# Windowed attention with a spectral feed-forward: two engine loops written out as straight code

### What is the reference?

```python
def attn(x):
    q, k, v = (heads(x @ W + b) for W, b in ((Wq, bq), (Wk, bk), (Wv, bv)))
    scores = einsum('bqhd,bkhd->bhqk', q, k) * 16 ** -0.5
    scores = where(allowed, scores, -inf)   # |i - j| <= 64, or i == 0, or j == 0
    return einsum('bhqk,bkhd->bqhd', softmax(scores), v).reshape(B, S, D) @ Wo + bo

def ffn(x):                                 # w is complex, with few columns that are not zero
    return real(ifft(fft(x) @ w)) + bias

x = x + layernorm(attn(layernorm(x)))
x = x + layernorm(ffn(layernorm(x)))
```

### What does the change do?

Both helpers lose their loop. `chunks` now calls the body of stage 1 eight times with constant numbers, and `bodies` calls the slots of all four bodies of stage 2 with constant numbers. The bodies, their order and the computation stay the same.

```diff
-    def chunks(eng, body, tail=1):
-
-        with eng.Fori(0, PAIRS - tail) as i:
-            for par in range(2):
-                body(i * 2 + par, par, i, False)
-        for pair in range(PAIRS - tail, PAIRS):
-            for par in range(2):
-                body(pair * 2 + par, par, pair, pair == PAIRS - 1)
+    def chunks(body):
+
+        for c in range(N1):
+            body(c, c % 2, c // 2, c >= N1 - 2)
...
-        chunks(act, body, tail=3)
+        chunks(body)
...
-    def bodies(eng, step):
-
-
-        for slot in range(SLOTS):
-            step(slot, 0, True, False)
-        with eng.Fori(1, BODIES - 1) as i:
-            for slot in range(SLOTS):
-                step(slot, i, False, False)
-        for slot in range(SLOTS + S_OUT + 1):
-            step(slot, BODIES - 1, False, True)
+    def bodies(step):
+
+        for i in range(BODIES):
+            last = i == BODIES - 1
+            for slot in range(SLOTS + (S_OUT + 1 if last else 0)):
+                step(slot, i, i == 0, last)
...
-        bodies(pe, step)
+        bodies(step)
```

More of the change, by code:

```diff
@@ L327, in _ @@
         sp.wait_ge(s["pads_out"], 16 * 4)
-        chunks(sp, body)
+        chunks(body)
         sp.wait_ge(s["consts_in"], 16 * 10)
@@ L420, in _ @@
         dve.wait_ge(s["ones_set"], 1)
-        chunks(dve, body)
+        chunks(body)
     @block.gpsimd
@@ L445, in _ @@
         rstd(0)
-        chunks(pool, body)
+        chunks(body)
     @block.scalar
@@ L543, in _ @@
             op.then_inc(s["rows_done"], 1)
-        chunks(pe, body)
+        chunks(body)
 def stage2(nc, own, b):
@@ L762, in _ @@
         stage1_stored(sp, b)
-        bodies(sp, step)
+        bodies(step)
         sp.wait_ge(out_st[0], 16 * (NT // 2 + 2))
@@ L1073, in _ @@
         stage1_stored(dve, b)
-        bodies(dve, step)
+        bodies(step)
     @block.scalar
@@ L1135, in _ @@
         act.wait_ge(s["eps_set"], 2)
-        bodies(act, step)
+        bodies(step)
     @block.gpsimd
@@ L1181, in _ @@
             nc.gpsimd.memset(tile[:, :, D:D + 1], (EPS * D) ** 0.5).then_inc(s["eps_set"], 1)
-        bodies(pool, step)
+        bodies(step)
 _INS = ["L0_attn_x", "L0_attn_Wq", "L0_attn_bq", "L0_attn_Wk", "L0_attn_bk", "L0_attn_Wv", "L0_attn_bv",
```

### Where does the old version spend its time?

How to read it: one execution, slowest core, us unless ns; L and a number is a source line. 1 busy time by engine, 2 the same in 40 slices (tenths; PEclk the granted TensorE clock), 3 DMA queues, 4 the chain that set the end, 5 groups by cost and what they waited for, 6 DMA issues and landing times.

```text
span 491.1 us, 15738 instructions
## 1 busy us (share of the span) xinstructions
PE 435.9 (89%) x5610; PEld 285.2 (58%) x5610; DVE 359.6 (73%) x757; ACT 263.4 (54%) x614; POOL 290.2 (59%) x426
## 2 busy tenths in 40 slices
PE   2889999798556949999999999799999999999984
PEld 2655555564323626666666666456666666677752
DVE  7688776575686446988978878577887888985654
ACT  1255555554001526666667666457666666678732
POOL 6024544243200536777787777557787778779933
PEclk9999999899776879999999999999999999999997
DMA  7617899987799591869769669493986967318200
GB/s 222 162 46 223 251 235 304 309 243 211 194 193 180 106 160 50 144 142 185 139 133 175 158 138 169 127 168 86 177 157 142 176 113 143 118 58 258 71 23 33
DMA packets 86088, 77.61 MB, mean 158 GB/s; under 512 B 8835, under 2 KB 82948, under 8 KB 86020
## 3 DMA queue, kind: packets, MB, share of 16 engines
q1 hardware_dynamic: 80164, 70.73, 64.5%
q10 hardware_dynamic: 5856, 5.94, 6.1%
HBM read 54.81 MB, written 21.57 MB: 156 GB/s over the span
## 4 chain that ended last, share of the span: by engine, by line
PE 57%; POOL 5%; issue 5%; DVE 4%; DMA 2%; ACT 0%; POOLq 0%; SPq 0%; DVEq 0%; ACTq 0%
PE psV L826 13%; PE psB L813 13%; PE psA L783 7%; PE psY L904 6%; PE psY L864 5%; PE psA L790 3%; PE psT L871 3%; DMA q_st<-shiftT 2%; PE psX L879 2%; POOL prob L1165 2%; PE psX L854 2%; POOL rs L1143 2%; POOL prob L1169 2%; PE psX L915 1%; DVE nmax L933 1%
## 5 line engine op out<-in xcount | busy, mean ns | idle before, releaser
L1097 ACT ACTIVATE prob<-psB 128x512 f32<-128x512 f32 x256 | 139.0, 595 | 98.4 <-PE psB L813 98.0
L933 DVE TENSOR_REDUCE nmax<-psA 128x4 f32<-128x768 f32 x120 | 114.3, 953 | 45.2 <-PE psA L790 44.1
L1165 POOL TENSOR_SCALAR_AFFINE_SELECT prob<-prob 128x512 f32<-128x512 f32 x128 | 84.3, 659 | 92.4 <-ACT prob L1097 91.0
L826 PE MATMUL psV<-prob,v_st 128*17 128x128 f32 x2048 | 83.4, 280 | 8.6 <-POOL prob L1169 7.3
L1169 POOL TENSOR_SCALAR_AFFINE_SELECT prob<-prob 128x512 f32<-128x512 f32 x128 | 87.0, 680 | 0.0
L813 PE MATMUL psB<-q_st,k_st 113*128 113x128 bf16 (+1 forms) x1024 | 81.5, 224 | 4.4 <-DMA q_st<-shiftT 3.6
L813 PEld LDWEIGHTS psB<-q_st,k_st 113*128 113x128 bf16 (+1 forms) x1024 | 60.4, 99 | 24.9 <-issue 17.0
L434 POOL TENSOR_TENSOR part<-left,part 128x1024 bf16<-128x1024 f32 x16 | 34.0, 2127 | 50.2 <-DVE part L361 50.2
L1143 POOL TENSOR_TENSOR rs<-ss,minus_half 128x1 f32<-128x1 f32 x99 | 53.7, 553 | 14.0 <-DVE ss L1044 12.2
L783 PE MATMUL psA<-k_st,q_st 49*64 49x192 bf16 x960 | 45.3, 264 | 16.9 <-PEq L147 7.0
L826 PEld LDWEIGHTS psV<-prob,v_st 128*17 128x17 f32 x2048 | 45.8, 97 | 23.7 <-POOL prob L1169 7.7
(11 more groups left out here) (150 smaller groups left out, 671.8 us busy)
## 6 DMA issues: line engine op xcount, KB each, us to landing
k_st<-k_parts SPq DMA_DIRECT2D x26, 288.0 KB
v_st<-v_rows SPq DMA_DIRECT2D x16, 408.0 KB, 6.6
q_parts<-part SPq DMA_DIRECT2D x16, 384.0 KB, 3.7
k_parts<-part SPq DMA_DIRECT2D x8, 768.0 KB, 3.8
q_st<-q_parts SPq DMA_DIRECT2D x26, 192.0 KB
k_st<-k_parts SPq DMA_DIRECT2D x26, 192.0 KB
v_rows<-vrow SPq DMA_DIRECT2D x8, 544.0 KB, 5.5
xin<-in_L_attn_x SPq DMA_DIRECT2D x33, 128.0 KB, 4.0
```

The costliest lines, as they stand in the source:

```text
L826: op = nc.tensor.matmul(b["psV"][32 * hq:32 * hq + DV, g * P:g * P + P], v_st[:, r, j + t, 4 * g + hq, :], prob[:, g, hq, t, :], start=(t ...
L933: nc.vector.tensor_reduce(out=nmax[:, fp, j, :].rearrange("p (a h) -> p a h", a=2)[:, :, 2 * g:2 * g + 2], in_=psum[:, :, 0:2 * AW].rearra ...
L1097: nc.scalar.activation(prob[:, g, 2 * (u % 2):2 * (u % 2) + 2, :, :].rearrange("p h t n -> p (h t n)"), b["psB"][u % 2][:, :], ACT.Exp).th ...
L1165: nc.gpsimd.affine_select(out=prob[:, g, :, 0, :], in_=prob[:, g, :, 0, :], pattern=[[0, 4], [-1, P]], compare_op=ALU.is_ge, fill=0.0, bas ...
```

### How fast was the old version?

| | before |
|---|---|
| time, median of 3 | 497.01 us (492.07 to 497.57) |
| the profiled execution's own time | 492.86 us |
| its span | 491.1 us |
| TensorE matmul busy | 435.9 us (89%) |
| VectorE busy | 359.6 us (73%) |
| GpSimd busy | 290.2 us (59%) |
| ScalarE busy | 263.4 us (54%) |
| chain that ended last | TensorE 57%, GpSimd 5%, issue 5%, VectorE 4%, DMA 2% |
| instruction queues | 47 and 21 packets, 0.77 and 0.17 MB |

### Faster or slower?

The kernel now needs 1.8% less time.

The changed kernel takes 487.28 us (484.83 to 490.57, 10 runs) against 496.43 us before (492.07 to 500.89, 10 runs): a ratio of 0.9822, with a 95% interval of 0.9785 to 0.9859. It is faster by 1.8%, about 9 us.

A forecast was written before the change was run, and what follows sets the result against it. The prediction took TensorE to bound the kernel where the change acts. From 497.01 us it took 5.1 us for stage 2's loop turn and 0.9 us for stage 1, giving 491.0 us, with a range of 484 to 499 us.

The forecast's parts named there:

- The turn of the loop, 5.1 us: Stage 2, between second and third body: removing TensorE's 3.04 us gap and the slower matmuls behind it saves 5.1 us.
- Registers in addresses and thresholds cost no time on the path: Stage 2's looped bodies: working out addresses and thresholds in registers adds no time, as tiles keep 9.57 us.
- The looped bodies keep the same pace: Stage 2: looped bodies pass a 128-row tile in 9.57 us like the straight first body; only the turn costs.
- Stage 1, 0.9 us: Stage 1: straight SyncE code may issue the transfer behind VectorE's 3.84 us input-block wait earlier, saving an estimated 0.9 us.
- The sum: Whole kernel: 497.01 us less 5.1 us for the turn and 0.9 us for stage 1 gives 491.0 us.
- The way to the other side: Third body or stage 1: one more instruction stop gives about 498 us, two 504; slower by over 1% had 0.18.

### Why was the prediction right, and where it was off?

The kernel became faster by 9.15 us, as forecast in direction; 491 us was forecast and 487.28 us measured, inside the range of 484 to 499 us. The main cause is TensorE's loop in stage 2; nothing else of the change shows a cost: with that loop put back alone the kernel took 496.60 us, as before (496.43), and with that loop alone written out it took 486.22 us, as after (487.28). At the loop's turn, and at some places elsewhere, TensorE's code is not there when it is wanted. Three things show that it is code: when the branch at the end of the loop was announced ahead of time, the stop at the loop's head fell from 2.86 to 0.29 us; each of the 41 stops of TensorE in stage 2 without a releaser, in ten traces, ends 1.2 to 2.1 us behind a 16,384-byte packet of the instruction queue; and the 35 of them that are not at the loop's head stand at the borders of code blocks, multiples of 256 instructions apart.

- **The turn of the loop, 5.1 us** (a gap of 3.0 us between the second and third body, and slower matmuls behind it, which straight code would remove). The mechanism was right and the size too small. The first trace of the kernel before, an execution of 492.86 us, has a stop of 3.04 us and slower matmuls behind it, and the tile across the turn loses 5.1 us. In a typical execution of 496.66 us it loses 6.5 us, and in the kernel with only this loop 8.4 us, in two stops of 2.86 and 3.18 us. The second came behind the loop's 14th matmul, where a block of code ends: the next packet started only at 318.34 us, and TensorE had run dry at 318.22. With the loop's head moved to the start of a 256-instruction block that second stop was gone in both traces. The slower matmuls are the clock: 0.50 to 0.59 of full speed was granted in the 2.6 to 3 us behind the stops, where TensorE had stood still, and the same 16 matmuls took 1.06 us at 0.50 and 0.63 us at 1.00. This part does not always come: in one trace with the head moved the clock stayed at 1.00 behind a stop of 2.89 us, and the tile lost 3.0 us.
- **"Registers in addresses and thresholds cost no time on the path."** Right as far as the spread shows: the two bodies written out with registers, no turn, took 488.45 us, 1.2 us over straight code.
- **"The looped bodies keep the same pace", and so cost nothing but the turn.** This is the step that failed. Most tiles do keep 9.35 or 9.57 us, and the forecast went by those. Others in and just behind the looped bodies took 9.7 to 10.7 us, with stops of 0.3 to 1.1 us, all but one of them in the middle of a group of matmuls, where no wait stands. In the first trace of before these tiles cost 3.9 us more than after, in the second 3.0 us. Their stops too end behind packets of code. That they belong to the loop is not shown: with TensorE's loop put back alone the one such stop away from the turn, 0.63 us, was in the straight first body.
- **Stage 1, 0.9 us.** This did not come. VectorE's wait for the input block was 3.84 us before and 4.22 us after, and TensorE began the chunk behind it at 92.61 us before and 93.08 us after. SyncE's loop was not what made that transfer late.
- **The sum.** 5.1 + 0.9 = 6.0 us were forecast; in the typical trace it is 6.5 + 3.0 + 0.0 = 9.5 us. The turn's loss differs from one execution to the next (5.1 and 6.5 us in the two traces of before), and the forecast took that of one.
- **The way to the other side: straight code held up by its own instructions.** It went the other way. GpSimd's stop in the first body stayed (7.32 us before, 7.03 after) and no new one came. Nor does the trace show that stop as one for code: in the trace of before the last packet of the other engines' instruction queue ended at 170.76 us, and GpSimd went on only at 178.08; what it waited for stays open. TensorE's stops for code fell from 6.13 and 5.45 us in the two traces of before to 0.2 us, and were 0.9 and 1.4 us in the two other programs in which TensorE makes no turn. About as much code is read either way: 47 packets of TensorE's queue before, 45 after, since the looped body was read again in its second pass.

In numbers: the code came in packets of 16,384 bytes, the stops away from the loop's head lie at borders 256 instructions apart, and an unannounced turn had a stop of 2.86 to 3.19 us. In straight code the stops at the borders sum to 0.2 to 1.4 us; in the looped programs blocks far from the turn also came late, by up to 1.7 us.

What stays open is why those other blocks come late, and why the looped programs show it more: 3 traces of straight programs have 5 such stops, 7 of looped ones have 30 away from the loop's head, 3 of these just behind it. Such a block's packet starts late, and the data loads are the candidate: in the 4 us behind a border the other queues' DMA share was 0.43 on average where the next packet began within 2 us, and 0.99 where it began over 4 us behind. That the two coincide is shown, not that one causes the other: no run changed the loads. The place of the borders alone does not set the total: the loop cost 9 to 10 us with the first border 102, 31 and about 253 instructions behind the loop's first matmul (496.43, 496.60 and 497.29 us). No cure of the turn short of straight code gave all of the gain: announced, the loop took 492.44 us; with its head moved, 497.29 us; with both, 496.83 us.

### What carries over to other kernels?

On an engine that bounds the kernel, look at a loop's turn, and at stops for which the profile shows no releaser, above all inside a group of instructions that has no wait; compare their ends with the packets of the instruction queue. If the packets show that the body is read again in each pass (here 47 packets looped, 45 straight), try that engine's loop written out alone: here one of five engines gave all of the 9 us. Read every tile of a stretch, not only the typical ones, and take a second trace where the profiled execution lies away from the median.

### What did the runs show of the hardware?

- After the turn the block behind the loop's head was usable 3.9 to 4.1 us after the head's first matmul: TensorE went on at 321.40 us behind a start at 317.53 with the loop put back alone, at 319.21 behind 315.29 when announced, at 321.65 behind 317.58 before. How much of that was a stop went with the work left in the head's own block: with 31 instructions (14 matmuls) up to the border the stops were 3.18 and 3.23 us, with 102 (47 matmuls), in the kernel before, 0.30 us in one trace and none over 0.15 us in the other.
- Announcing the branch took 2.6 us from a stop of 2.86 us; with the registers of two whole bodies the kernel took 1.2 us more than without, within the spread.
- Padding a program to align its loop moved the stops and did not lower the time: 497.29 us against 496.60 us.
- The same program's executions spread by 6 to 11 us (484.83 to 490.57 straight, 489.27 to 500.35 with the head moved).
